# Causal attention scores packed into 768 columns in place of 1024

**Trace summary.** The page is one execution under the profiler, slowest core; times in us unless marked ns, Lnnn a source line. Parts: engine busy times, 40 slices in busy tenths (PEclk is TensorE's granted clock), DMA queues, the critical chain, the costliest instruction groups (busy, mean ns, idle before and its releaser), DMA issues. The chain is left out here.

```text
span 1426.1 us, 25147 instructions
## 1 busy us (share of the span) xinstructions
PE 1279.1 (90%) x9396; PEld 1061.4 (74%) x9396; DVE 781.4 (55%) x1807; ACT 729.5 (51%) x1297; POOL 531.3 (37%) x745
## 2 busy tenths in 40 slices
PE   9899999989999999996788889888888888999995
PEld 7576776757999999995555656656666556999995
DVE  4886878774111111112665688986877655533332
ACT  6464756652322233221456677778767656444441
POOL 2113040402000000004797888878769223332222
PEclk9999999999999999998998999999999999999998
DMA  9674472901977777822100011010010615322221
GB/s 349 269 184 130 114 183 71 259 25 52 321 259 262 268 268 261 326 105 84 41 1 4 9 42 34 1 38 20 12 38 20 250 55 185 61 43 49 41 44 12
DMA packets 71272, 170.81 MB, mean 120 GB/s; under 512 B 8572, under 2 KB 47489, under 8 KB 61168
## 3 DMA queue, kind: packets, MB, share of 16 engines
q1 hardware_dynamic: 55520, 144.33, 31.5%
q0 software_dynamic: 10224, 16.09, 4.9%
q10 hardware_dynamic: 5408, 8.78, 1.7%
HBM read 122.78 MB, written 48.07 MB: 120 GB/s over the span
## 5 line engine op out<-in xcount | busy, mean ns | idle before, releaser
L1198 ACT ACTIVATE b_ht<-ps,b_b 128x154 f32<-128x154 f32 x256 | 85.3, 387 | 200.5 <-PE ps L1165 187.0
L1213 DVE TENSOR_SCALAR b_yt<-ps,b_b 128x154 f32<-128x154 f32 x64 | 21.2, 373 | 238.8 <-PE ps L1178 238.8
L2353 POOL DMA_INDIRECT experts<-ye,gidx_all x32 | 32.0, 1000 | 319.8 <-SPq L1104 309.3
L1165 PE MATMUL ps<-b_xet,ring 128*128 128x154 f32 x1024 | 141.1, 295 | 1.0 <-DVE b_xet L1206 1.0
L1178 PE MATMUL ps<-b_ht,ring 128*128 128x154 f32 x1024 | 139.7, 294 | 0.4 <-DVE b_yt L1213 0.4
L1178 PEld LDWEIGHTS ps<-b_ht,ring 128*128 128x128 f32 x1024 | 136.3, 189 | 0.6 <-issue 0.6
L1165 PEld LDWEIGHTS ps<-b_xet,ring 128*128 128x128 f32 x1024 | 135.7, 189 | 1.1 <-DVE b_xet L1206 1.1
L2637 POOL DMA_INDIRECT out_dram<-d_yd,d_to x39 | 60.8, 1558 | 146.7 <-DVE d_yd L2605 119.5
L1538 DVE TENSOR_REDUCE c_mx<-ps 128x8 f32<-128x1024 f32 x64 | 77.7, 1214 | 51.9 <-PE ps L1482 51.9
L2586 DVE TENSOR_TENSOR d_g<-d_gs,ps 128x512 f32<-128x512 f32 x37 | 25.4, 688 | 122.3 <-PE ps L2523 122.2
L1477 PE MATMUL ps<-experts 64*128 64x512 f32 x256 | 77.1, 674 | 16.3 <-ACT experts L1574 6.8
(11 more groups left out here) (345 smaller groups left out, 2969.3 us busy)
## 6 DMA issues: line engine op xcount, KB each, us to landing
ring<-in_w SPq DMA_DIRECT2D x64, 1024.0 KB, 5.3
xd<-zero SPq DMA_DIRECT2D x6, 3120.0 KB, 24.8
a_kp<-in_ctx_k SPq DMA_DIRECT2D x8, 1024.0 KB, 17.0
d_xd<-xd SPq DMA_DIRECT2D x39, 130.0 KB, 2.4
xe<-zero SPq DMA_DIRECT2D x1, 4928.0 KB, 35.2
b_xe<-xe SPq DMA_DIRECT2D x32, 154.0 KB
ye<-b_ye ACTq DMA_DIRECT2D x32, 154.0 KB
experts<-in_wd SPq DMA_DIRECT2D x1, 4608.0 KB
```

The source lines that it names most:

```text
L1165: r = pe.matmul(ps[:, b, CAP * (m % 2):CAP * (m % 2) + CAP], w1r[:, slot, k, P * m:P * m + P], xet[:, e % 2, k, :], start=(k == 0), stop=( ...
L1198: r = a.activation(ht[:, e % 2, m, :], ps[:, b, CAP * (m % 2):CAP * (m % 2) + CAP], ACT.Gelu, bias=b1[:, e, m:m + 1])
```

**Old kernel.**

| | before |
|---|---|
| median of 3 runs | 1427.24 us (1426.59 to 1428.86) |
| profiled execution | span 1426.1 us |
| TensorE matmul busy | 1279.1 us (90%) |
| VectorE busy | 781.4 us (55%) |
| ScalarE busy | 729.5 us (51%) |
| GpSimd busy | 531.3 us (37%) |
| third stretch | from about 650 us to 1215 us |

**Computes.**

```python
sim = jnp.einsum('bhid,bhjd->bhij', q, k) / math.sqrt(hd)
sim = jnp.where(causal, neg, sim)
# adaptive_temperature_softmax(sim):
original_probs = jax.nn.softmax(logits, axis=-1)
entropy = jnp.sum(-original_probs * jnp.log(original_probs + 1e-09), axis=-1, keepdims=True)
beta = jnp.where(entropy > 0.5, jnp.maximum(poly_result, 1.0), 1.0)   # a quartic of the entropy
attn = jax.nn.softmax(logits * beta, axis=-1)
out = jnp.einsum('bhij,bhjd->bhid', attn, v)
...
# last block: q, k = rope(q), rope(k); k, v repeated 4 times over the heads
scores = jnp.where(causal[None, None], jnp.einsum('bqhd,bkhd->bhqk', q, k) * scale, neg)
attn = jnp.einsum('bhqk,bkhd->bqhd', jax.nn.softmax(scores, axis=-1), v)
# then a top-2 router and 8 gated experts
```

**Change tried.** A query below 64 sees no key above 63. The change leaves that quarter of the scores out. A unit's tile is 768 columns. The first 512 hold queries 64 to 127 against all keys, for four heads on the lower 64 partitions and for the other four on the upper; the last 256 hold queries 0 to 63 against keys 0 to 63, with the two sets of heads exchanged. Scores are made in 64x64 tiles of TensorE, six products in place of two, and only the diagonal blocks are masked. Six transposes replace eight, and sixteen products with the values replace eight. Passes along heads are split in two instructions, for the wide and the narrow part; passes without a view by head stay one. The values of odd heads are stored with the halves of the keys exchanged, in three copies. The last stretch's weight loads follow the smaller tiles.

```diff
+H2 = P // 2
+WIDE, NARROW = 4 * P, 4 * H2
+DU = WIDE + NARROW
 ...
     def scores(self, c, g, u):
         b0 = self.place(g, u).b0
-        return c.ps[:, b0:b0 + 2, :].rearrange("p b (h k) -> p (b h) k", k=P)
+        return c.ps[:, b0:b0 + 2, :].rearrange("p b n -> p (b n)")[:, 0:DU]
+
+
+def parts(x):
+    return (x[:, 0:WIDE].rearrange("p (h k) -> p h k", k=P), slice(0, 4)), (x[:, WIDE:DU].rearrange("p (h k) -> p h k", k=H2), slice(4, 8))
+
+
+def wide(x, of, k):
+    return x[:, of, None].to_broadcast([P, 4, k])
 ...
+        begin, rows = P * s, [slice(H2 * b, H2 * b + H2) for b in range(2)]
+        late = [ps[rows[b], b0, :].rearrange("p (i a k) -> p i a k", i=2, k=H2) for b in range(2)]
+        early = [ps[rows[1 - b], b0 + 1, 0:NARROW] for b in range(2)]
         for b in range(2):
-            pe.matmul(ps[:, b0 + b, :], l.qt[64 * b:64 * b + 64, ch, P * s:P * s + P], l.kp[64 * b:64 * b + 64, ch, :, P * s:P * s + P],
-                      start=True, stop=False, tile_position=(64 * b, 0), skip_group_check=True)
-        for half in range(2):
-            for b in range(2):
-                row = slice(64 * b, 64 * b + 64)
-                m = pe.matmul(ps[:, b0 + b, :].rearrange("p (h k) -> p h k", k=P)[:, :, 64 * half:64 * half + 64], con["later"][row, P * half:P * half + P],
-                              con["same"][row, :], start=False, stop=True, tile_position=(64 * b, 0), skip_group_check=True)
+            pe.matmul(late[b][:, :, 0:4:3, :], l.qt[rows[b], ch, begin + H2:begin + P], l.kp[rows[b], ch, :, begin:begin + H2],
+                      start=True, stop=True, tile_position=(H2 * b, H2 * b), skip_group_check=True)
+        for b in range(2):
+            pe.matmul(early[b], l.qt[rows[b], ch, begin:begin + H2], l.kp[rows[b], ch, :, begin:begin + H2],
+                      start=True, stop=False, tile_position=(H2 * b, H2 - H2 * b), skip_group_check=True)
+        for b in range(2):
+            pe.matmul(late[b][:, :, 1:3, :], l.qt[rows[b], ch, begin + H2:begin + P], l.kp[rows[b], ch, :, begin + H2:begin + P],
+                      start=True, stop=False, tile_position=(H2 * b, H2 * b), skip_group_check=True)
+        for b in range(2):
+            pe.matmul(early[b], con["later"][rows[b], :], con["same"][rows[b], :],
+                      start=False, stop=True, tile_position=(H2 * b, H2 - H2 * b), skip_group_check=True)
+        for b in range(2):
+            m = pe.matmul(late[b][:, :, 1:3, :], con["later"][rows[b], :], con["same"][rows[b], :],
+                          start=False, stop=True, tile_position=(H2 * b, H2 * b), skip_group_check=True)
 ...
-        for h in range(NU):
-            m = pe.transpose(ps[:, there.b0 + h // 4, P * (h % 4):P * (h % 4) + P], d[:, h, :], con["ident"])
+        for n in range(DU // P):
+            m = pe.transpose(l.scores(c, g, u)[:, P * n:P * n + P], d[:, P * n:P * n + P], con["ident"])
         m.then_inc(*l.tr.up())
 ...
-            r, half = h % 4, h // 4
-            m = pe.matmul(ps[32 * r:32 * r + 32, there.bs, P * half:P * half + P], l.vv[:, s, NU * ch + h, :], d[:, h, :],
-                          start=True, stop=True, tile_position=(0, 32 * r), skip_group_check=True)
+        for half in range(2):
+            for r in range(4):
+                pe.matmul(ps[32 * r:32 * r + 32, there.bs, P * half + H2:P * half + P], l.vv[:, s, NU * ch + 4 * half + r, :],
+                          d[:, P * r + H2 * half:P * r + H2 * half + H2], start=True, stop=True, tile_position=(0, 32 * r), skip_group_check=True)
+        for half in range(2):
+            for r in range(4):
+                keys, at_col = slice(H2 * (r % 2), H2 * (r % 2) + H2), WIDE + P * (r // 2) + H2 * (1 - half)
+                m = pe.matmul(ps[32 * r:32 * r + 32, there.bs, P * half:P * half + H2], l.vv[keys, s, NU * ch + 4 * half + r, :],
+                              d[keys, at_col:at_col + H2], start=True, stop=True, tile_position=(H2 * (r % 2), 32 * r), skip_group_check=True)
         m.then_inc(*l.pv.up())
 ...
-        v.tensor_reduce(l.mx[u][:, :], both, AX, ALU.max).then_inc(*c.dv.up())
+        for x, of in parts(both):
+            m = v.tensor_reduce(l.mx[u][:, of], x, AX, ALU.max)
+        m.then_inc(*c.dv.up())
         done = c.dv.now()
         yield at("sb", u)
         v.wait_ge(*done)
         if len(UNITS) * g + u >= l.n_d:
             v.wait_ge(*earlier(l.pv, g, u, l.n_d))
-        v.tensor_tensor(l.d[u % l.n_d][:, :, :], both, l.mx[u][:, :, None].to_broadcast([P, NU, P]), ALU.subtract).then_inc(*l.dd.up())
+        for (x, of), (d, _) in zip(parts(both), parts(l.d[u % l.n_d])):
+            m = v.tensor_tensor(d, x, wide(l.mx[u], of, x.shape[2]), ALU.subtract)
+        m.then_inc(*l.dd.up())
 ...
-        a.activation(d[:, :, :], d[:, :, :], ACT.Exp).then_inc(*l.ee.up())
+        a.activation(d[:, :], d[:, :], ACT.Exp).then_inc(*l.ee.up())
         yield at("pt", u)
         a.wait_ge(*l.tr.at(g, u))
-        a.activation(d[:, :, :], l.scores(c, g, u), ACT.Copy).then_inc(*l.pt_in.up())
+        a.activation(d[:, :], l.scores(c, g, u), ACT.Copy).then_inc(*l.pt_in.up())
 ...
+def head_values(a, out, src):
+
+    a.activation(out(slice(0, P), 0), src(slice(0, P), 0), ACT.Copy)
+    a.activation(out(slice(0, H2), 1), src(slice(H2, P), 1), ACT.Copy)
+    return a.activation(out(slice(H2, P), 1), src(slice(0, H2), 1), ACT.Copy)
 ...
-            a.activation(one.vv[:, :, :, 0:HD], ps[:, TOP, :].rearrange("p (s h e) -> p s h e", s=GS, e=HD), ACT.Copy).then_inc(*one.v_in.up())
+            head_values(a, lambda part, odd: one.vv[part, :, odd:NH:2, 0:HD],
+                        lambda part, odd: ps[part, TOP, :].rearrange("p (s h e) -> p s h e", s=GS, e=HD)[:, :, odd:NH:2, :]).then_inc(*one.v_in.up())
 ...
-                a.activation(l[:, :, :], e[:, :, :], ACT.Ln, bias=tiny[:, 0:1]).then_inc(*ln.up())
+                a.activation(l[:, :], e[:, :], ACT.Ln, bias=tiny[:, 0:1]).then_inc(*ln.up())
 ...
-                pool.tensor_tensor(e, e, wide(zz[u]), ALU.mult).then_inc(*pn.up())
+                for x, of in parts(e):
+                    m = pool.tensor_tensor(x, x, wide(zz[u], of, x.shape[2]), ALU.mult)
+                m.then_inc(*pn.up())
                 yield at("pr", u)
                 pool.wait_ge(*ln.at(g, u))
-                pool.tensor_tensor(e, e, l, ALU.mult).then_inc(*pr.up())
+                pool.tensor_tensor(e[:, :], e[:, :], l[:, :], ALU.mult).then_inc(*pr.up())
 ...
-                pool.tensor_tensor(d, d, wide(po[u]), ALU.mult).then_inc(*db.up())
+                for x, of in parts(d):
+                    m = pool.tensor_tensor(x, x, wide(po[u], of, x.shape[2]), ALU.mult)
+                m.then_inc(*db.up())
 ...
-            for s in range(GS):
-                m = a.activation(two.vv[:, s, :, 0:HD].rearrange("p (g r) e -> p g r e", r=4),
-                                 ps[:, MIX, 4 * HD * s:4 * HD * s + 4 * HD].rearrange("p (g e) -> p g e", e=HD)[:, :, None, :].to_broadcast([P, 4, 4, HD]), ACT.Copy)
-            m.then_inc(*two.v_in.up())
+            head_values(a, lambda part, odd: two.vv[part, :, :, 0:HD].rearrange("p s (g r) e -> p (s g) r e", r=4)[:, :, odd:4:2, :],
+                        lambda part, odd: ps[part, MIX, 0:4 * HD * GS].rearrange("p (n e) -> p n e", e=HD)[:, :, None, :].to_broadcast([part.stop - part.start, 4 * GS, 2, HD])).then_inc(*two.v_in.up())
 ...
-    later = np.concatenate([np.where(key + 64 * half > p[None, :], NEG, 0.0) for half in range(2)], 1)
+    later = np.where(key > np.arange(64)[None, :], NEG, 0.0)
```

More of the change, by code:

```diff
@@ L1432, in __init__ @@
         self.qt, self.kp, self.vv = big("qt_" + name, [P, KD, GT]), big("kp_" + name, [P, KD, 4, GT]), big("vv_" + name, [P, GS, NH, 32])
-        self.d = [big("d_%s%d" % (name, u), [P, NU, P]) for u in range(n_d)]
+        self.d = [big("d_%s%d" % (name, u), [P, DU]) for u in range(n_d)]
         self.mx, self.rz = ([sb("%s_%s%d" % (x, name, u), [P, NU]) for u in range(len(UNITS))] for x in ("mx", "rz"))
@@ L1613, in phase_c @@
         x_first = shared("x_first", [P, GS, D])
-        ent, lnp = ([shared("%s%d" % (name, n), [P, NU, P]) for n in range(2)] for name in ("ent", "lnp"))
+        ent, lnp = ([shared("%s%d" % (name, n), [P, DU]) for n in range(2)] for name in ("ent", "lnp"))
         one = Attention(c, sb, "1", (0, 1, 2), 4, shared)
-        upto_queries, upto_mix = arena.used - 4 * NU * P - KD * GT - GS * NH * 32, arena.used
+        upto_queries, upto_mix = arena.used - 4 * DU - KD * GT - GS * NH * 32, arena.used
         ct, phi = ([sb("%s%d" % (name, n), shape) for n in range(2)] for name, shape in (("ct", [P, KD, GT]), ("phi", [P, GS, P])))
@@ L1784, in unit @@
                     a.wait_ge(*earlier(hr, g, u, 2))
-                a.activation(e[:, :, :], d[:, :, :], ACT.Exp).then_inc(*ez.up())
+                a.activation(e[:, :], d[:, :], ACT.Exp).then_inc(*ez.up())
                 yield at("ln", u)
@@ L1801, in unit @@
```

(19 more changed lines are left out.)

**Effect.** Change in run time: -1.6%.

| | before | after |
|---|---|---|
| median | 1427.62 us (4 runs, 1426.59 to 1428.86) | 1403.70 us (4 runs, 1402.86 to 1408.46) |
| profiled span | 1426.1 us | 1401.8 us |
| ratio of the times | | 0.9838, 95% interval 0.9820 to 0.9855 |

The kernel is 23.9 us faster.

What follows compares the result with a forecast made beforehand. No engine alone was taken to pace the third stretch; several nearly full ones share it, plus waits along a unit's chain. Side-by-side savings of 21 to 37 us were taken at nearly their mean, 30 us, giving 1397 us, range 1378 to 1417.

Steps and rivals of the forecast that it cites:

- The gain of the stretch: Third stretch: all engines' savings shorten it by 21 to 37 us, with 30 us expected at the end.
- GpSimd 31 us: Third stretch: unsplit product from 2.36 to about 1.8 us, two split ones some 0.2 less each, 31 us over 32 units.
- VectorE 21: Third stretch: each split pass saves 0.11 us; four passes in 32 units and two in 32 more give 21 us.
- ScalarE's wide passes: Third stretch: about 0.23 us saved per pass, four passes and two passes over 32 units each, 44 us.
- its added value copies: ScalarE in the third stretch: additional value copies take back some 7 us of its 44 us saving.
- TensorE's transposes: Third stretch: one transpose in four goes, saving 17 us of 70.
- TensorE's score products: Third stretch: smaller score tiles, if four work side by side, save about 25 us of 77.
- The value products: TensorE in the third stretch: more and shorter value products take back some 8 us.
- TensorE's share: Third stretch: fewer transposes and smaller score tiles, less the value products' extra, save about 34 us.
- the mean of the engines' savings: Third stretch: savings lie side by side, so nearly their mean, 30 us, shows, since waits along the chain shorten too.
- The last tiles only move earlier: End of the kernel, after the third stretch: the last tiles were claimed only to move earlier; no separate size given.
- The rival: TensorE pauses more, its granted clock falls longer, 64x64 tiles do not overlap: 1440 us; slower overall given chance 0.07.

**Why the prediction was right.**

The time was forecast as 1397 us in a range of 1378 to 1417 and measured as 1403.7: direction, range and most of the size were right. The main cause is that a quarter fewer columns shortened nearly every pass of the attention stretch, so it ended 31.5 us earlier; 6.9 us of that were lost again at the start of the last stretch.

- **The gain of the stretch, forecast as 30 us, was 31.5 us at its end.** It was 33.0 us counted from its own start, which lay 1.5 us later in that execution. The amounts of work forecast per engine were nearly right too: GpSimd 31 us forecast and 32 measured (197.2 to 165.0), VectorE 21 and 23 (232.8 to 209.8), ScalarE's wide passes 44 and 41 (203.1 to 162.3), its added value copies 7 and 8, TensorE's transposes 17 and 16 (70.4 to 54.5).
- **TensorE's score products were sized too high.** 25 us were forecast from smaller tiles side by side. A unit's block of products and masks took 1.28 us before and 1.12 us after, 0.16 us less, or 10 us in 64 units. The value products took 0.15 us a unit longer (0.57 to 0.72 us), some 10 us, where 8 were forecast. So TensorE's share was some 16 us, not 34.
- **That the gain would be the mean of the engines' savings was wrong, and that the number came out was in part luck.** With the measured savings (23, 33, 32 and 16 us) the mean is 26 us and not 30, and the engines don't count alike. With GpSimd's work alone put back into the changed kernel (26.4 us) it lost 9.0 us, and shortening GpSimd alone in the old kernel brought 10.0 us. With ScalarE's 41 us put back it lost 2.5 us, with VectorE's 1.6 us (copies of 29 us, in part waiting) and with eight transposes in place of six nothing; none of these three is told from scatter. All four together cost 19.5 us, against a sum of 12.5, and VectorE's and TensorE's additions, 1.0 us alone, cost 7.9 on top of the other two. So GpSimd's time is felt most, and the others' seems to be felt mostly when GpSimd and ScalarE are long as well. With all four put back the stretch was still 13.9 us shorter than the old one. What holds that part, the shorter score block, waits along a unit's chain, the granted clock (0.93 before and 0.96 after between 700 and 950 us, which also differs between runs) or something else, is open.
- **"The last tiles only move earlier" was the step that failed, and it is why the time lies 7 us above the forecast.** The change frees 1280 KB of the shared tile, and its last weight load, which waits for the last transposes, grew from 256 to 1536 KB. The wait for it grew from 6.82 to 10.84 us, and behind it TensorE's clock was granted at 0.69, so the first products took 8.43 us in place of 5.56. With the freed columns loaded at the start of the stretch, in an otherwise equal kernel, the wait was 7.27 us, the products took 5.56 us again and the time was 1398.6 us.
- **The rival did not happen.** It had TensorE pause more, its granted clock fall and the 64x64 tiles not overlap. The mean granted clock was 0.976 before and 0.977 after; in the early window it rose from 0.91 to 0.97. The tiles did overlap: score products in different 64x64 tiles started 0.02 us apart and ran side by side, and the whole block was shorter than the old one. The Trainium skill, TensorEngine Tiling (Array Packing), section "Key Properties", says that different tiles can execute their weight loads and products in parallel, which the trace agrees with (products of 0.43 us at 977.60 and 977.62 us). It also says that changing the tiling mode drains TensorE; no run here prices that.

**What to carry to other kernels.**

When a change shrinks buffers, look at every transfer whose bounds were derived from them: here freed space was loaded with the last piece, on the path, and one line moved forward was worth 5 us. In a stretch that several engines share in fixed orders, a saving is worth what its return costs: a third of its size on GpSimd, and on the others alone no more than the scatter of the runs. And room on an engine is not room at a given place in its order, nor beside any other engine: moving 40 us of products from GpSimd to VectorE, which had borne 29 us of copies for 1.6, made the kernel 13.6 us slower, with the two engines' products holding each other up.

**What the runs showed of the hardware.**

- VectorE's product of 256 columns with both inputs in SBUF took about 0.42 us undisturbed. When it began inside a product of GpSimd, it ended 0.27 to 0.29 us behind that one, in 14 cases, and took 0.59 to 1.35 us. When it began first, GpSimd's product of 512 columns took 1.22 to 1.29 us in place of 1.04.
- A plain VectorE copy of 32 columns between SBUF tiles took 0.17 to 0.18 us in about half of its places, and 1.04 us when it began 0.8 us into a product of GpSimd that ended 0.04 us before it. Its mean in this stretch was 300 to 403 ns.
- Two pairs of additional 64x64 products with bf16 inputs inside a block of 64x64 score products lengthened the block by nothing: 1.12 us with them and without.
- A wait of 10.8 us, in which TensorE worked about half of the time, was followed by 10 us at a granted clock of 0.69; after a wait of 7.3 us, of which it worked 5.75, the same products ran at their full-clock durations.
